# Constant matmuls with unread results in TensorE's early waits, in an eight-core language-model tower

### What does this kernel compute?

```python
h = jnp.take(weight.T, tokens, axis=0) + bias                      # 2048 x 256 per core
# state layer on x = layernorm(h), N = 64
B_t   = x @ WB.T + bB
Delta = softplus(x @ Wd.T + bd)
dA    = exp(A * Delta);  dB = (dA - 1) / (A + EPS) * B_t
Ct    = shifted cumprod(dA)
s     = cumsum(dB / (Ct + EPS))
h     = h + (Ct * Ct * s) @ Wo.T + bo
# FFN on layernorm(h), hidden = 1024
f = gelu(layer_norm(x, g1, b1) @ ternary(w1).T + b1)
h = h + layer_norm(f, g2, b2) @ ternary(w2).T + b2
```

### Which lines change?

A constant tile `busy` of ones is set by GpSimd. TensorE multiplies it by itself, 128x128 by 128x512 in bf16, into the bank `O[0]`, at six places of its order: 8 times ahead of `turn1(0)` (after the first statistics are there), 8 times ahead of `turn1(1)`, 12 times ahead of `project(2)`, twice ahead of `hidden_shift`, twice ahead of `turn2(0)`, and 7 times ahead of `first_product(0, 0)`. Only the first group has waits of its own. Nobody reads the results, and the order of everything else on every engine stays.

```diff
+        busy = sb("busy", [P, QW], BF16)
...
             nc.gpsimd.memset(ones_row[:, :], 1.0).then_inc(pool_const, 1)
+            nc.gpsimd.memset(busy[:, :], 1.0).then_inc(pool_const, 1)
...
+            def stay_warm(n, bank):
+
+                for _ in range(n):
+                    nc.tensor.matmul(bank[:, :], busy[:, 0:P], busy[:, :], start=True, stop=True)
+
+            def warm_before_turn():
+
+                pe.wait_ge(mv1_done, 2)
+                pe.wait_ge(pool_const, 5)
+                pe.wait_ge(winv_done, 1)
+                stay_warm(8, O[0])
+
...
-            warm_up(); widen_bias(); weight_sums(0); turn1(0); project(0); project(1); weight_sums(1); turn1(1)
-            project(2); project(3); turn1(2); attention_out(0); attention_out(1); hidden_shift(); turn1(3); project(4)
-            project(5); turn2(0); attention_out(2); first_product(0, 0); output_sums(); first_product(0, 1)
+            warm_up(); widen_bias(); weight_sums(0); warm_before_turn(); turn1(0); project(0); project(1); weight_sums(1); stay_warm(8, O[0]); turn1(1)
+            stay_warm(12, O[0]); project(2); project(3); turn1(2); attention_out(0); attention_out(1); stay_warm(2, O[0]); hidden_shift(); turn1(3); project(4)
+            project(5); stay_warm(2, O[0]); turn2(0); attention_out(2); stay_warm(7, O[0]); first_product(0, 0); output_sums(); first_product(0, 1)
```

### What did one profiled run look like?

The page is one execution under the profiler, slowest core; times in us unless marked ns, Lnnn a source line. Parts: engine busy times, 40 slices in busy tenths (PEclk is TensorE's granted clock), DMA queues, the critical chain, the costliest instruction groups (busy, mean ns, idle before and its releaser), DMA issues.

```text
span 143.5 us, 2114 instructions; the slowest of 8 cores (139.0 to 143.5 us)
## 1 busy us (share of the span) xinstructions
PE 109.3 (76%) x632; PEld 74.2 (52%) x632; DVE 120.5 (84%) x332; ACT 104.4 (73%) x162; POOL 49.2 (34%) x52
## 2 busy tenths in 40 slices
PE   5900105840889984799999999999999999999900
PEld 5800104640757542234455657856886668868900
DVE  5386279998988596889798899989999999999962
ACT  3260662999996779997978898998998979566000
POOL 5458889887000300000300070070620009448050
PEclk9985555765585599559999999999999999999995
DMA  1849999953200000000000009009000040450965
GB/s 9 163 111 249 164 158 170 135 78 52 37 0 5 0 2 0 0 0 0 0 0 0 5 0 146 0 7 146 2 2 0 5 146 0 72 79 0 172 217 195
DMA packets 8595, 9.07 MB, mean 63 GB/s; under 512 B 836, under 2 KB 7880, under 8 KB 8584
## 3 DMA queue, kind: packets, MB, share of 16 engines
q0 software_dynamic: 4224, 4.20, 20.2%
q1 hardware_dynamic: 4360, 4.75, 12.6%
HBM read 4.75 MB, written 2.10 MB: 48 GB/s over the span
## 4 chain that ended last, share of the span: by engine, by line
PE 48%; DVE 16%; ACT 15%; DMA 9%; issue 8%; POOL 1%; DVEq 1%; POOLq 0%; ACTq 0%
PE H L1062 14%; PE X L1031 6%; PE O L1094 6%; PE X L1094 5%; PE X L1047 4%; DMA sq<-w_t 4%; DMA E<-table,idx 4%; PE T L976 3%; DVE acc L776 2%; PE O L1108 2%; DVE u_lo L760 2%; PE X L1121 2%; PE X L1108 2%; DVE x_lo L742 2%; ACT gf L536 2%
## 5 line engine op out<-in xcount | busy, mean ns | idle before, releaser
L496 ACT ACTIVATE gf<-H,b_eff,gelu_scale 128x512 f32<-128x512 f32 x32 | 24.4, 774 | 6.9 <-PE H L1062 6.6
L1062 PE MATMUL H<-x_hi,t 128*128 128x512 f16 x64 | 25.2, 394 | 1.8 <-ACT x_hi L486 1.7
L360 POOL DMA_INDIRECT E<-table,idx x14 | 23.0, 1640 | 6.8 <-issue 3.5
L1062 PE MATMUL H<-x_lo,t 128*128 128x512 f16 x64 | 25.3, 395 | 0.0
L760 DVE SCALAR_TENSOR_TENSOR u_lo<-gf,g_s,u_hi 128x512 f16<-128x512 f32 x32 | 22.9, 742 | 1.1 <-ACT u_hi L505 1.1
L367 POOL TENSOR_SCALAR rs<-mv 128x4 f32<-128x4 f32 x4 | 1.1, 275 | 53.2 <-DVE mv L609 53.2
L505 ACT ACTIVATE u_hi<-gf,g_s 128x512 f16<-128x512 f32 x28 | 18.9, 715 | 0.0
L976 PE MATMUL T<-ident,xn 128*128 128x128 f32 x64 | 11.4, 336 | 8.9 <-DVE xn L641 8.6
L515 ACT ACTIVATE sq<-gf 128x1024 f32<-128x1024 f32 x16 | 16.7, 1052 | 0.1
L976 PEld LDWEIGHTS T<-ident,xn 128*128 128x128 f32 x64 | 9.5, 176 | 10.8 <-DVE xn L641 8.7
L1094 PE MATMUL O<-t,u_lo 128*128 128x258 f16 x64 | 15.0, 272 | 0.0
(11 more groups left out here) (161 smaller groups left out, 257.4 us busy)
## 6 DMA issues: line engine op xcount, KB each, us to landing
E<-end_bias_b POOLq DMA_DIRECT2D x4, 512.0 KB, 5.5
out<-E SPq DMA_DIRECT2D x3, 512.0 KB, 3.4
sq<-w_t SPq DMA_DIRECT2D x2, 512.0 KB, 5.7
acc<-w_t SPq DMA_DIRECT2D x4, 256.0 KB, 5.9
mat<-mats SPq DMA_DIRECT2D x1, 384.0 KB, 6.4
E<-table,idx POOLq DMA_INDIRECT x16, 5.3
out<-E SPq DMA_DIRECT2D x1, 256.0 KB, 2.2
out<-E SPq DMA_DIRECT2D x2, 128.0 KB, 2.1
```

The lines of the kernel that those rows point to most:

```text
L360: nc.gpsimd.indirect_dma_start(out=E[:, t, :], out_offset=None, in_=table, in_offset=where, compute_op=ALU.add).then_inc(gathered[t], 16)
L496: nc.scalar.activation(gf[:, m, :], H[m % 2][:, :], ACT.Gelu, scale=gelu_scale[:, :], bias=b1_eff[:, m:m + 1]).then_inc(gelu_done, 1)
L1062: last = nc.tensor.matmul(H[m % 2][:, :], t1[:, k, m * P:(m + 1) * P], x[:, g % 2, k, :], start=(k == 0 and x is x_hi), stop=(k == KD - 1 ...
```

### What were the times without the change?

| what | value |
|---|---|
| median of 3 runs | 146.67 us (145.92 to 146.87) |
| the profiled execution's own time | 145.25 us |
| its span on the slowest core (core 5) | 143.5 us |
| spans of the 8 cores | 139.0 to 143.5 us |
| mean granted TensorE clock of the 8 cores | 0.843 to 0.932 |
| TensorE matmul busy | 109.3 us (76%) |
| TensorE weight load busy (beside the matmuls) | 74.2 us (52%) |
| VectorE busy | 120.5 us (84%) |
| ScalarE busy | 104.4 us (73%) |
| GpSimd busy | 49.2 us (34%) |
| chain that ended last, by engine | TensorE 48%, VectorE 16%, ScalarE 15%, DMA 9%, issue 8% |

### What did the forecast say?

Between 30 and 65 us a relay of waits through TensorE's half-clock projections was taken to bound the kernel. Gains of 6.4 minus 0.4 us, limited by ScalarE's waits and the clock, were taken as 3 us: 143.6 us, range 141.6 to 146.0.

### Did it help?

The kernel now needs 1.9% more time.

The kernel became slower: 147.38 us (median of 20 runs) against 145.0 us for the kernel before (20 runs, the three of the first table among them). The ratio is 1.0194, 95% interval 1.0152 to 1.0236. The profiled execution took 147.85 us; its slowest core, core 1, has a span of 146.1 us, and the eight spans go from 142.0 to 146.1 us, with a mean of 144.0 us (143.6 us in the runs that the ratio compares).

What follows compares the result with a forecast made beforehand.

Steps and rivals of the forecast that it cites:

- the projections come down to about 2.0 and 3.5 us, and some 3 us of ScalarE's waits are given back: Second and third units' projections: 3.4 us less together at full clock, while ScalarE can give back only some 3 us of waits.
- The chain of waits: Between 30 and 65 us TensorE, ScalarE and VectorE wait in turn for one another, and the chain passes through TensorE's projections.
- if the clock holds at full rate: Condition for the gains of 3.4, 1.2 and 1.8 us on TensorE; the clock was expected probably not to hold everywhere.
- Its reading of the low stretches: Each stretch of low clock on TensorE between 30 and 65 us follows an idle gap or very thin matmuls.
- The 1.2 us: Small matmuls and transposes on TensorE at 44 to 48 us were to give about 1.2 us at full clock.
- The price of the pair ahead of the hidden shift: Only the two filler matmuls ahead of the hidden shift clearly lie on the chain, costing 0.4 us.
- The FFN's first products: Products and sums from 60 to 64 us were to give about 1.8 us more at full clock.
- The way to the other side: Slower if filler does not raise the clock: twelve and seven overrun gaps, ending near 149.5 us; slower by over 1%, chance 0.08.

Runs made afterwards that it cites:

- the late filler alone: Whole change without its 28 early filler matmuls, leaving 2 ahead of the hidden shift, 2 ahead of turn2(0), 7 ahead of the first FFN product; 145.18 us, ratio 1.003.
- the four variants: Whole change with early filler only (146.68 us), late only (145.18 us), 5 more matmuls ahead of the attention outputs (144.9 us), or no pair ahead of hidden shift (146.73 us).

### Why was the prediction wrong?

The forecast was 143.6 us, about 2% faster, with a chance of 0.08 for a loss of over 1%. The kernel became 2% slower (147.38 against 145.0 us, ratio 1.0194).

**The main cause.** The filler ahead of the first transposes and of the second unit's projections put TensorE at full clock early, where that was worth nothing, and took it away from the two attention outputs behind. With that early filler alone the kernel took 146.68 us beside 145.25 us for the kernel before; with the late filler alone it took 145.18 us. From the first attention output to the hidden shift the mean of the cores rose from 2.87 to 4.75 us with the whole change and to 4.38 us with the early filler alone. Five more filler matmuls in the wait just ahead of the attention outputs brought it down to 3.32 us and the whole kernel to 144.9 us.

**The step that failed first: the projections come down to about 2.0 and 3.5 us, and some 3 us of ScalarE's waits are given back.** Those of the second unit did come down, from 3.72 to 2.39 us in the mean of the cores. But from their start to the first attention output it is 5.40 us before and 5.60 us after. The attention output needs a PSUM bank (memory that TensorE writes its results to) that ScalarE empties, and ScalarE is busy with other work until then. ScalarE's timeline in the kernel before, core 5, and the busy time of that core (the fourth busy time is ScalarE's):

```profile
36.99 2.06 ACT L418 ACTIVATE xn<-E,nb,rs 128x256 f32<-128x256 f32 x4
...
40.99 0.56 ACT L441 ACTIVATE bt<-X,bb_s,a_inv 64x256 f32<-64x256 f32 x1
```

```profile
36.00:40.00 4.00, 3.65 (x9) 2.85 (x10) 3.77 (x17) 3.88 (x11) 0.00 (x0) 0.50 0.21 31
```

and ScalarE's in the kernel after, core 1:

```profile
37.95 2.06 ACT L420 ACTIVATE xn<-E,nb,rs 128x256 f32<-128x256 f32 x4
...
41.95 0.56 ACT L443 ACTIVATE bt<-X,bb_s,a_inv 64x256 f32<-64x256 f32 x1
```

In both the emptying starts 4.00 us after the normalisation, and the attention output starts 0.20 us after it ends (41.75 and 42.71 us). The chain of waits, read alone, had put 3.75 us of these projections on the path; the engine that takes their result was full beside them (ScalarE was busy for 3.88 us of the 4 from 36 to 40 us). ScalarE's spare time, which the forecast counted on, lies later, from 44 to 52 us.

There the third unit's projections were to give 1.7 us, but less hangs on them. Behind them in TensorE's order, the third attention output waits for the second unit's state, which ScalarE and VectorE make. It starts 6.44 to 6.60 us after ScalarE begins with the cumulative decays of that unit (`ct`), on every core of the kernels before and after and of the four variants, whether the third unit's projections take 3.60 or 5.49 us. ScalarE and then TensorE, in the kernel before, core 5, with projections of 5.21 us:

```profile
48.06 0.60 ACT L467 ACTIVATE ct<-dsum,decay_bias,a_neg 128x256 f32<-128x256 f32 x1
54.51 0.38 PE L1043 MATMUL X<-bo,ones 3*128 3x512 bf16 x1 [0.47 <-DVE lc L729]
```

and with the five extra filler matmuls, core 1, with projections of 4.13 us:

```profile
47.62 0.60 ACT L469 ACTIVATE ct<-dsum,decay_bias,a_neg 128x256 f32<-128x256 f32 x1
54.06 0.38 PE L1057 MATMUL X<-bo,ones 3*128 3x512 bf16 x1 [0.47 <-DVE lc L731]
```

So even with the clock kept up through the first two attention outputs the third came no earlier: from the first to the third the mean of the cores is 12.24 us before and 12.26 us with the five extra matmuls (14.03 us with the change as it stands). What quicker projections do bring forward is the first gelu on ScalarE: with the five extra matmuls, where they take 3.75 us in the mean instead of 4.36 us, it starts 7.70 instead of 8.25 us after the third attention output. No gain is left of it at the end (144.9 against 145.25 us; mean core spans of the compared runs 141.2 and 141.1 us).

**The step that failed next, by the change's own doing: if the clock holds at full rate.** In the kernel before, the projections and transposes at half clock filled the time from 36 to 41 us, and the clock rose behind them, in time for the attention outputs: 1.13 us each on six of the eight cores. TensorE of one of them, core 0, where the granted clock is 0.50 until 39 us and 1.00 from 40 to 43 us:

```profile
34.79 3.75 PE L1031 MATMUL X<-xnT,mat 128*128 128x256 f32 x8 [4.07 <-ACT xnT L424]
38.34 1.85 PE L976 MATMUL T<-ident,xn 128*128 128x128 f32 x8
...
40.49 1.13 PE L1047 MATMUL X<-mat,lc 64*128 64x256 f32 x4
...
41.87 1.13 PE L1047 MATMUL X<-mat,lc 64*128 64x256 f32 x4
```

At full clock TensorE is done early and, on the slowest core, stands idle for 0.79 and 1.55 us; it is busy there for 1.37 us of the 3 us from 39 to 42 us, and the clock falls right behind, between 43 and 43.5 us. The attention outputs take 1.93 and 2.07 us, and the third unit's projections, which were to drop from 5.21 to 3.5 us, still take 5.08 us. On this core the granted clock was 0.50 from 12 to 24 us, with little work on TensorE until the filler, and 1.00 from 28 to 40 us behind it. The Trainium skill (page "TensorE: Matmul & The Clock Gate", section "What's actually happening") has it that the array's default state is throttled and activity releases it. The trace agrees in these two stretches. The forecast allowed that the clock would not be held everywhere, but only as a smaller gain: it did not ask what would be lost where the clock had been full before.

Its reading of the low stretches was too narrow as well: each, it said, follows an idle gap or very thin matmuls. On core 5 of the kernel before the clock fell from 1.00 to 0.50 between 43.5 and 44 us, while TensorE had been busy without a break since 41.75 us with the two attention outputs, ahead of the thin matmuls of the hidden shift at 45.15 us. The 1.2 us that the forecast expected from those matmuls and the transposes behind them did not come: from the hidden shift to the third unit's projections it is 2.18 us before and 2.10 us after.

**The price of the pair ahead of the hidden shift was too small.** It was put at 0.4 us, the full-clock price. Where the clock had fallen it costs 0.83 us. Only where the clock had stayed up did it cost what was forecast: with the late filler alone the stretch is 3.17 or 3.18 us on five of the cores, against 2.73 or 2.74 us on six cores of the kernel before, and what follows, up to the end of the third unit's projections, is then 0.94 us shorter in the mean (6.54 to 5.60 us).

**The FFN's first products gave what was expected, and it was paid for.** From the first product to the third the cores need 1.74 us less (7.14 to 5.40 us in the mean; 1.8 us was forecast). But the seven filler matmuls ahead of them start the first product 1.74 us later after the third attention output began (2.55 to 4.29 us). On five of the eight cores they run at half clock for most or all of the time, 2.8 to 3.2 us for seven where they run unbroken, and so overrun the wait that they were to fill. From the beginning of the third attention output to the third product it is 9.69 us in both kernels.

**The way to the other side was named, with a mechanism that holds only in part.** The forecast saw a loss if the filler failed to raise the clock, with twelve and seven that overrun their gaps. The seven did so on five cores. But the early filler raised the clock and the twelve fitted, in 2.75 us; the loss came from where the clock fell afterwards.

What stays open: which of the three early groups does the damage was not separated, nor what the pair costs in the time of the whole change (146.73 us without it; the mean span of the cores is then 143.0 us, against 143.6 us with it, timed apart from the other kernels, and 141.1 us before).

### What carries over to other kernels?

Before filling TensorE's waits, look who takes the result of the work that is to become quicker: where that engine is full, the work only ends earlier and leaves a new gap. Then follow the granted clock past the filled stretch, as a full clock in one place can be a half clock on the path a few microseconds later; price each filler matmul that stands ahead of real work at half rate. Filler that stops short of the next critical matmuls can be worse than none, here by 1.2%.

### What did the runs show of the hardware that was not expected?

TensorE can be granted half clock for long while its rows show it busy without a break: in the kernel after, core 1, 3.00 of 3.00 us from 45 to 48 and from 48 to 51 us at 0.50. A busy share near one in the profile is therefore no sign of a full clock.

The same filler matmul starts every 0.22 us at one level (twelve in 2.75 us) and every 0.42 us at the other (eight in 3.60 us, on the same core). This fits the two start-to-start figures for 512 columns in the Trainium skill (page "TensorE: Matmul & The Clock Gate", section "Wait — 56ns, not 53.3ns?"), 215.7 and 426.7 ns.
